# Key maxima through DRAM instead of through TensorE

## What was changed

VectorE writes key_max in the order block, half. TensorE turns one group of ten chunks with one transpose; ScalarE copies the result to key_rows and stores it to DRAM (key_scratch), on its own DMA queue. Each piece's maxima (two rows, or one for the third piece of a chunk) are then read from DRAM with a broadcast to all 128 partitions, 256 or 128 KB written. The loads of chunk 0 are issued in step 16 of stage 1, those of chunk 1 after product 18 of stage 1, all others by ScalarE ahead of an exponential, two pieces ahead, into two buffers in unused parts of `fused`. shift_keys reads SBUF and waits for the load. The splits, the selecting matrix and all spreading matmuls are gone.

```diff
@@ -66,9 +66,10 @@
 MAXIMUM_AT, SECOND_MAXIMUM_AT = (3, 5), (5, 7)
 GROUP = S // 2
 GJ = GROUP * JC
-SPLIT_AT = 11
 GROUP_AT = 14
-THIRD_SPREAD_AT = (2, 4)
+FIRST_MAXIMA_AT = 16
+FIRST_MAXIMA = ((4928, 5440, 5952), (5120, 5632, 6144))
+MAXIMA_AT = 17 * PX
 RESULTS = 3
 Y_SLOTS = 6
 QUARTERS = (2, 3, 0, 1)
@@ -86,6 +87,7 @@
 def build(nc, x_rows, x_keys, x_pos, conv_w, conv_wT, fusion_wT, proj_wT, w1T, w2T, vectors, gamma, bands,
           map_scales, identity, out):
     y_dram = nc.dram_tensor("y_scratch", [OWN, P, CT * POS], F32).ap()
+    key_dram = nc.dram_tensor("key_scratch", [S * TILES, P], F32).ap()
     sig_dram = nc.dram_tensor("sig_scratch", [H2, W2], F32).ap()
 
     with ExitStack() as ctx:
@@ -145,8 +147,7 @@
         chan_max = sb("chan_max", [P, SLOTS, CT])
         rescale = sb("rescale", [P, SLOTS, CT])
         key_max = sb("key_max", [P, S, TILES])
-        key_maxT = sb("key_maxT", [2 * GJ, S // GROUP, C], F32R)
-        select = sb("select", [2 * GJ, GJ], F32R)
+        key_rows = sb("key_rows", [2 * GJ, S // GROUP, P])
         vq_scale = sb("vq_scale", [P, CT])
         vq_hi = sb("vq_hi", [P, CT, C + 2], F32R)
         vq_lo = sb("vq_lo", [P, CT, C + 2], F32R)
@@ -413,8 +413,11 @@
             return max_bank if s >= S - 2 and n == 0 else px_bank
 
 
-        def spread_bank(s, n):
-            return px_bank if s < 3 and (s * PIECES + n) % 2 else max_bank
+        def maxima_of(s, n):
+            width = min(2, JC - 2 * n) * C
+            if s < 2:
+                return fused[:, 1 - s, FIRST_MAXIMA[s][n]:FIRST_MAXIMA[s][n] + width]
+            return fused[:, (s * PIECES + n) % 2, MAXIMA_AT:MAXIMA_AT + width]
 
 
         def fused_of(s):
@@ -655,19 +655,8 @@
 
 
             def key_maxima(s):
-                dve.tensor_reduce(key_max[:, s, :], x_rows_of(s), AX.X, ALU.max).then_inc(keymax_ready, 1)
-
-
-            def split_maxima(g):
-                maxima_of = key_max[:, g * GROUP:(g + 1) * GROUP, :].rearrange("p s (h j) -> p h s j", h=CT)
-                hi, lo = (key_parts[:, g, :, n, :].rearrange("p h (s j) -> p h s j", j=JC) for n in range(2))
-                dve.wait_ge(keymax_ready, (g + 1) * GROUP)
-                for h in range(CT):
-                    dve.tensor_copy(hi[:, h], maxima_of[:, h]).then_inc(parts_ready, 1)
-                for h in range(CT):
-                    dve.wait_ge(parts_ready, 2 * CT * g + h + 1)
-                    dve.tensor_tensor(lo[:, h], maxima_of[:, h], hi[:, h].bitcast(F32), ALU.subtract).then_inc(
-                        parts_ready, 1)
+                dve.tensor_reduce(key_max[:, s, :].rearrange("p (j t) -> p t j", t=CT), x_rows_of(s).rearrange(
+                    "p (t j) c -> p t j c", t=CT), AX.X, ALU.max).then_inc(keymax_ready, 1)
 
 
             def merge(s):
@@ -702,11 +691,14 @@
 
             def shift_keys(s, n):
                 dve.wait_ge(keys_loaded[s % 2], 16 * fills(s, 2))
-                dve.wait_ge(spread, s * PIECES + n + 1)
+                if s < 2:
+                    dve.wait_ge(first_maxima_loaded[s], 16 * PIECES)
+                else:
+                    dve.wait_ge(maxima_loaded[(s * PIECES + n) % 2], 16 * fills((s - 2) * PIECES + n, 2))
                 r = min(2, JC - 2 * n)
                 piece = piece_of(slot4(s % 2), n)
-                dve.tensor_tensor(piece, piece, spread_bank(s, n)[:, 0:r * C].rearrange(
-                    "p (a r c) -> p a r c", a=1, c=C).broadcast_to([P, CT, r, C]), ALU.subtract).then_inc(spread_used, 1)
+                dve.tensor_tensor(piece, piece, maxima_of(s, n).rearrange(
+                    "p (a r c) -> p a r c", a=1, c=C).broadcast_to([P, CT, r, C]), ALU.subtract).then_inc(keys_shifted, 1)
 
             first_tile_maxima()
             maxima(0)
@@ -1082,7 +1071,18 @@
 
             def keep_key_maxima(g):
                 act.wait_ge(maxima_turned, g + 1)
-                act.activation(key_maxT[:, g, :], group_bank[g][0:2 * GJ, 0:C], ACT.Copy).then_inc(key_maxT_ready, 1)
+                act.activation(key_rows[:, g, :], group_bank[g][0:2 * GJ, 0:P], ACT.Copy).then_inc(key_rows_ready, 1)
+                act.wait_ge(key_rows_ready, g + 1)
+                act.dma_start(key_dram[g * 2 * GJ:(g + 1) * 2 * GJ], key_rows[:, g, :]).then_inc(key_stored, 16)
+
+
+            def load_maxima(s, n):
+                r = min(2, JC - 2 * n)
+                first = (s * JC + 2 * n) * CT
+                act.wait_ge(key_stored, 16 * (s // GROUP + 1))
+                loaded = first_maxima_loaded[s] if s < 2 else maxima_loaded[(s * PIECES + n) % 2]
+                act.dma_start(maxima_of(s, n), key_dram[first:first + r * CT].rearrange("(a n) p -> a (n p)", a=1).broadcast_to(
+                    [P, r * C])).then_inc(loaded, 16)
 
             scales(0)
             exponentials(0)
@@ -1096,6 +1096,9 @@
                     high_weights(PRODUCT_AT[s])
                 if s == GROUP_AT:
                     keep_key_maxima(0)
+                if s == FIRST_MAXIMA_AT:
+                    for n in range(PIECES):
+                        load_maxima(0, n)
                 if s == HIGH_AT:
                     act.wait_ge(conv_loaded, 48)
                     act.activation(w_hi[:], wt[:], ACT.Copy).then_inc(w_hi_ready, 1)
@@ -1103,9 +1106,16 @@
             exponentials(S - 1)
             high_expo(S - 1)
 
+            act.wait_ge(product_done, S - 1)
+            for n in range(PIECES):
+                load_maxima(1, n)
+
 
             def exp_keys(s, n):
-                act.wait_ge(spread_used, s * PIECES + n + 1)
+                g = s * PIECES + n
+                act.wait_ge(keys_shifted, g + 1)
+                if 2 * PIECES <= g + 2 < S * PIECES:
+                    load_maxima((g + 2) // PIECES, (g + 2) % PIECES)
                 piece = piece_of(slot4(s % 2), n)
                 act.activation(piece, piece, ACT.Exp).then_inc(keys_exp, 1)
 
@@ -1357,30 +1367,11 @@
 
 
             def turn_key_maxima(g):
-                pe.wait_ge(parts_ready, 2 * CT * (g + 1))
+                pe.wait_ge(keymax_ready, (g + 1) * GROUP)
 
                 pe.wait_ge(bias_steps, 7)
-                for h in range(CT):
-                    last = pe.transpose(group_bank[g][0:2 * GJ, h * P:(h + 1) * P], key_parts[:, g, h].rearrange(
-                        "p n a -> p (n a)").bitcast(F32), ident[:])
-                last.then_inc(maxima_turned, 1)
-
-
-
-            def spread_maxima(s, n):
-                pe.wait_ge(select_ready, 1)
-                pe.wait_ge(key_maxT_ready, s // GROUP + 1)
-                if s < 3:
-
-                    pe.wait_ge(spread_used, max(0, s * PIECES + n - 1))
-                else:
-                    pe.wait_ge(spread_used, s * PIECES + n)
-                for j in range(2 * n, min(2 * n + 2, JC)):
-                    row = s % GROUP * JC + j
-                    last = pe.matmul(spread_bank(s, n)[:, j % 2 * C:(j % 2 + 1) * C],
-                                     select[:, row:row + 1].broadcast_to([2 * GJ, P]), key_maxT[:, s // GROUP, :],
-                                     start=True, stop=True)
-                last.then_inc(spread, 1)
+                pe.transpose(group_bank[g][0:2 * GJ, 0:P], key_max[:, g * GROUP:(g + 1) * GROUP, :].rearrange(
+                    "p s n -> p (s n)"), ident[:]).then_inc(maxima_turned, 1)
 
             pe.wait_ge(small_loaded, 32)
             turn_maxima(0)
@@ -1413,19 +1404,9 @@
                     product_tiles(s, turn_at, spread_at)
                     spread_m(s + 2)
                     last = product_tiles(s, spread_at, TILES)
-                elif s < S - 1:
+                else:
                     pe.wait_ge(expo_ready, expo_parts(s))
                     last = product_tiles(s, 0, TILES)
-                else:
-                    pe.wait_ge(expo_ready, expo_parts(s))
-
-                    for n in range(PIECES):
-                        product_tiles(s, n, n + 1)
-                        spread_maxima(0, n)
-                    for n in range(PIECES):
-                        product_tiles(s, PIECES + 2 * n, PIECES + 2 * n + 2)
-                        spread_maxima(1, n)
-                    last = product_tiles(s, 3 * PIECES, TILES)
                 last.then_inc(product_done, 1)
                 if s in PRODUCT_AT:
                     multiply_weights(PRODUCT_AT[s])
@@ -1481,12 +1462,11 @@
                     pe.wait_ge(conv_used[t], conv_before(s) + 1)
 
                 if s == 0:
-                    pe.wait_ge(key_maxT_ready, 2)
+                    pe.wait_ge(key_rows_ready, 2)
                 if s < S - 2:
                     pe.wait_ge(px_used, 2 * s + n)
                 else:
                     pe.wait_ge(px_used, 2 * s - 1 + n)
-                    pe.wait_ge(spread_used, S * PIECES)
                 if bank_of(s, n) is px_bank:
                     pe.wait_ge(att_exp, len([c for c in GATE_AT if c <= s + 1]))
                 for r in range(2):
@@ -1541,10 +1521,6 @@
```

(34 more changed lines are left out.)

## What the kernel has to compute

```python
v = x.reshape(B, C, N)
key_sm = softmax(v, axis=1)          # over channels: needs max over C for each position
q_sm = softmax(v, axis=2)
vq = einsum('bcn,bdn->bcd', v, q_sm)
out = einsum('bcn,bcd->bnd', key_sm, vq).reshape(B, C, H, W)
out = gamma * out + x
y = einsum('bchw,oc->bohw', out, conv_w) + conv_b
# layer 1: wavelet transform, 1x1 fusion of y, spatial and channel gates, projection, inverse transform, plus y
```

## Where the time went without the edit

| | before |
|---|---|
| time, median of 3 runs (lowest to highest) | 734.13 us (734.01 to 734.51) |
| the profiled execution: its time, its span on the slowest core | 734.1 us, 732.1 us |
| PE busy, DVE, ACT, POOL (share of the span) | 92%, 76%, 52%, 60% |
| PE busy from 20 to 225 us (205 us) | 178.64 us |
| PE busy from 300 to 585 us (285 us) | 285.00 us |
| DVE, ACT, POOL busy from 300 to 585 us | 187.92, 165.21, 145.85 us |
| mean share of the DMA engines busy from 300 to 585 us | 0.58 |
| spreading matmuls (L1380) | 100, median record 282 ns |
| key shifts (L708): busy, idle before them, released by the spreading | 62.0 us, 27.4 us |

### Profiler output for the unedited kernel

The page is one execution under the profiler, slowest core; times in us unless marked ns, Lnnn a source line. Parts: engine busy times, 40 slices in busy tenths (PEclk is TensorE's granted clock), DMA queues, the critical chain, the costliest instruction groups (busy, mean ns, idle before and its releaser), DMA issues.

```text
span 732.1 us, 11751 instructions; the slowest of 8 cores (729.1 to 732.1 us)
## 1 busy us (share of the span) xinstructions
PE 669.9 (92%) x4555; PEld 636.1 (87%) x4555; DVE 558.5 (76%) x858; ACT 384.0 (52%) x520; POOL 438.7 (60%) x170
## 2 busy tenths in 40 slices
PE   0789989979879899999999999999999999889995
PEld 0567778867768799999999999999999999889995
DVE  5899999999996567747473867577675766679987
ACT  1344435444444466564554556655575564376663
POOL 0789988979887665536362635555554633007876
PEclk9999999999999899999999999999999999999998
DMA  8953445334242637746556585557545548335995
GB/s 230 281 150 115 129 116 144 112 104 140 77 143 73 179 110 242 186 151 185 173 154 207 144 252 145 154 161 201 174 131 177 156 145 248 123 134 171 262 359 216
DMA packets 70023, 123.60 MB, mean 169 GB/s; under 512 B 2688, under 2 KB 60688, under 8 KB 66640
## 3 DMA queue, kind: packets, MB, share of 16 engines
q1 hardware_dynamic: 69440, 120.86, 55.1%
q10 hardware_dynamic: 528, 1.98, 1.1%
HBM read 96.61 MB, written 26.23 MB: 168 GB/s over the span
## 4 chain that ended last, share of the span: by engine, by line
PE 70%; DVE 21%; POOL 3%; DMA 3%; issue 2%; ACT 0%; SPq 0%; DVEq 0%; POOLq 0%
PE psum L1440 53%; DVE tile_max L634 10%; PE psum L1349 6%; PE psum L1354 4%; PE psum L1495 2%; DVE chan_max L645 2%; DMA out<-result 2%; PE psum L1380 2%; POOL expo L994 1%; DVE result L931 1%; PE psum L1334 1%; DMA early_rows<-in_x_rows 1%; DVE vqT L679 1%; PE psum L1512 1%; PE psum L1326 1%
## 5 line engine op out<-in xcount | busy, mean ns | idle before, releaser
L1008 POOL TENSOR_TENSOR key_lo<-load_ring,key_hi 128x1024 fp32r<-128x1024 f32 (+1 forms) x57 | 107.9, 1909 | 163.1 <-ACT key_hi L1121 163.1
L1440 PE MATMUL psum<-vq_hi,key_hi 128*128 128x258 f32 x380 | 109.4, 288 | 1.5 <-DVE vq_lo L751 1.5
L1440 PE MATMUL psum<-vq_lo,key_hi 128*128 128x258 f32 x380 | 107.7, 284 | 0.0
L1440 PE MATMUL psum<-vq_hi,key_lo 128*128 128x258 f32 x380 | 107.4, 283 | 0.0
L1440 PE MATMUL psum<-o_hi,g_hi 128*128 128x320 f32 x320 | 102.8, 321 | 0.0
L1440 PE MATMUL psum<-o_lo,g_hi 128*128 128x320 f32 x320 | 98.9, 309 | 0.0
L1440 PE MATMUL psum<-o_hi,g_lo 128*128 128x320 f32 x320 | 98.9, 309 | 0.0
L1014 POOL TENSOR_TENSOR o_lo<-out,o_hi 128x1280 fp32r<-128x1280 f32 x20 | 79.6, 3978 | 29.7 <-ACT o_hi L1129 29.7
L764 DVE RECIPROCAL attn_inv<-psum 128x2 f32<-128x2 f32 x100 | 17.0, 170 | 100.6 <-PE psum L1440 100.4
L768 DVE SCALAR_TENSOR_TENSOR out<-psum,attn_inv,out 128x256 f32<-128x256 f32 x200 | 87.6, 479 | 3.7 <-DVE attn_inv L764 0.2
L708 DVE TENSOR_TENSOR load_ring<-load_ring,psum 128x1024 f32<-128x1024 f32 (+1 forms) x60 | 62.0, 1036 | 27.5 <-PE psum L1380 27.4
(11 more groups left out here) (206 smaller groups left out, 1880.5 us busy)
## 6 DMA issues: line engine op xcount, KB each, us to landing
out<-in_x_pos SPq DMA_DIRECT2D x20, 1280.0 KB, 7.4
load_ring<-in_x_keys SPq DMA_DIRECT2D x20, 1280.0 KB, 8.0
y_scratch<-y_out SPq DMA_DIRECT2D x20, 640.0 KB, 4.8
out<-result SPq DMA_DIRECT2D x19, 640.0 KB, 9.6
load_ring<-in_x_rows SPq DMA_DIRECT2D x8, 1280.0 KB, 7.9
late_rows<-in_x_rows SPq DMA_DIRECT2D x4, 1280.0 KB, 7.5
last_rows<-in_x_rows SPq DMA_DIRECT2D x4, 1280.0 KB, 7.7
load_ring<-y_scratch SPq DMA_DIRECT2D x4, 1280.0 KB, 11.5
```

Of the source, the lines that this page charges most:

```text
L1008: pool.tensor_tensor(piece_of(by_place(key_lo_of(s)), n), piece_of(slot4(s % 2), n), piece_of(by_place(key_hi_of(s)), n).bitcast(F32), ALU ...
L1440: last = pe.matmul(dst, a, x, start=(n == 0), stop=(n == 3 * len(pairs_) - 1))
```

## On the chip

The kernel now needs 4.5% more time.

| | before | after |
|---|---|---|
| time, median of four runs (lowest to highest) | 734.3 us (734.0 to 753.6) | 772.5 us (766.5 to 797.4) |
| the profiled execution: time, span of its slowest core | 734.1 us, 732.1 us | 766.5 us, 764.2 us |
| spans of its eight cores | 729.1 to 732.1 us | 751.8 to 764.2 us |

The ratio is 1.0449, with an interval from 1.0419 to 1.0479: the change made the kernel slower by 4.5%.

A forecast was written before the change was run, and what follows sets the result against it. The prediction took TensorE, busy in all 285 us from 300 to 585 us, to bound the kernel. Its sum was 734.1 - 11.0 (spreads) - 2 (last merge) + 4 (late load) = 725 us, range 720 to 732 us.

The forecast's parts named there:

- Eighteen steps give back 0.61 us each: In the second stage, spreading matmuls leave TensorE: five per step cost 0.61 us, so eighteen steps give back 11.0 us.
- A load takes about 4 us, which fits but for once: Second-stage loads of maxima, two pieces ahead: about 4 us each, fitting the 5.2 us available, except for chunk 3.
- The stall in front of chunk 3: Chunk 3's first exponential stands behind all of keep_y, so VectorE waits before its last shift and TensorE stands some 4 us.
- The last merge starts 2 us earlier: Between the stages, without ten spreads (1.2 us) and with shifts done during the product, the merge starts about 2 us earlier.
- The way to slower that was named: Small loads queue behind 1,280 KB loads, take 7 us, stall eight steps without convolution by 2 us: 741 us; slower had chance 0.09.
- the extra 13 MB slow everything: Rival theory formed after the result, no chance given: added DMA traffic (136.8 against 123.6 MB) slows the kernel as a whole.

## Afterwards

### Why the prediction was wrong

The prediction was 725 us, faster by 9; the kernel took 772.5 us in the median and 766.5 us in the execution that was profiled, against 734. These are times of the slowest core. The variants below are compared by the undisturbed span, the median of a die's four cores, which is 730.2 to 730.5 us for the kernel before and 755.9 us for the changed one. A step is the work on one chunk of positions in the second stage.

**The main cause, which no term of the sum held: the shift's second operand went from PSUM to SBUF.** The prediction costed the shift as unchanged and looked only at what fed it. With both inputs in SBUF it and GpSimd hold each other up: GpSimd's split of the attention output (o_lo, 1,280 elements for each partition) went from 3.98 to 6.39 us, the shift from 1.04 to 1.36 us in the mean, and in two or three of the steps 8, 12 and 16 of every core a 0.18 us operation of VectorE took 2.95 us, until GpSimd was done. The shift alone is not slower: with no GpSimd operation beside it, a shift of two blocks took 1.20 to 1.23 us with either placement. Shown by the operand alone: the kernel before, given an SBUF operand and no load at all, went from 730.2 to 748.7 us; the changed kernel, given a PSUM operand (values left in a bank, not the maxima), from 755.9 to 738.4 us; and with all loads made in good time the two places differ by 22.9 us. So it costs 17.5 to 23 us.

**"Eighteen steps give back 0.61 us each", 11 us in all, because TensorE's matmuls set the length of a step: this step of the prediction failed.** The steps of stage 2 did not shorten: 15.8 us without a convolution and 23.2 us with one, against 15.7 and 23.0. TensorE no longer set their length; it stood before its transposes of the maps, which wait for VectorE, and VectorE now spent 1.93 us on the shift in front of them in place of 1.21. With the operand in PSUM and the loads in good time the same steps took 15.1 and 22.4 us, the 0.6 us of the prediction. Steps 8, 12 and 16, which hold a small sigmoid, grew by 2 us (17.0 to 19.0) in place of shrinking by 0.6. (Eighteen is the number of chunks; step 0 held the matmuls of two, so there are seventeen such steps, and the 11 us are the same.)

**"A load takes about 4 us, which fits but for once": the size was off, and so was the count.** The 256 KB loads took 6.3 us in the median, 8.3 and 10.0 us for the two that the chain of waits went through in step 1, and 11.7 us at most; 4 us had been taken from a broadcast of 640 KB in 6.0 us, as if a smaller load waited less behind other traffic. The 128 KB loads took 3.4 us in the median. The stall in front of chunk 3, put at 4 us, came with a second one in front of chunk 2's last piece, and the step grew from 23.4 to 36.6 us. With the operand in PSUM it was still 35.3 us, so this part is the loads'. The load for the first piece of a later chunk, which the prediction did not look at, is late too: with only the six loads of chunks 2 and 3 made early and the operand in PSUM the kernel stood at 731.0 us, level with before, and with all loads six pieces ahead in place of two at 720.6 us. In the changed kernel late loads cost 12 us (755.9 to 743.5 us), with the operand in PSUM 18 us (738.4 to 720.6 us).

**"The last merge starts 2 us earlier": on half of the cores, and for the same reason not on the others.** Between the stages VectorE shifts chunk 1 and then merges the last product. The merge started at 238.0 to 239.8 us on four cores and at 242.1 to 243.0 us on the other four, against 239.8 to 241.4 us before. On the late four the two shifts in front of it took 3.2 and 2.7 us in place of 1.22 and 0.69, on the early four only the last was held up. With the operand in PSUM it started at 237.2 to 239.0 us (the four cores of the undisturbed die), about the 2 us of the prediction.

**The way to slower that was named** (loads of 7 us that each stall TensorE by 2 us, 741 us) had a mechanism that does cost time, but not the one of the operand. That the extra 13 MB slow everything is refuted as the main cause: they are all still moved at 720.6 us. A part of it may stand: with all loads early and the operand in PSUM, one 1,280 KB load of keys took up to 18.5 us (up to 10.7 us before) and stretched step 3 to 29.4 us in place of 22.4 us.

"SBUF — State Buffer" in the Trainium skill, section "Who interferes with whom", states the rule that was missed, that a VectorE instruction with at most one SBUF input, outside the 2-port perf modes, doesn't contend with GpSimd, and one with two does where GpSimd reads SBUF. The runs agree for the shift: o_lo took 3.8 to 4.15 us beside shifts with a PSUM operand, 5.8 to 6.8 us beside shifts with an SBUF operand. The 0.18 us operation that took 2.95 us has one SBUF input, and no run here shows in which mode it ran. "DMA: Bandwidth & Descriptors" in the Trainium skill, section "Queues, rings and completion order", states that a transfer's semaphore increment on a DMA engine lands only after all earlier writes of that engine, across its queues. The small loads that took 8 to 10 us beside SyncE's large ones agree with that, and as well with plain sharing of the engines; no run here tells the two apart.

What stays open: why the key load that step 3 waits for took 10 to 18.5 us with all loads earlier, and how much of the growth of the spread between the eight cores (3 to 12 us) belongs to each cause.

### What to carry to other kernels

When a change moves an operand between PSUM and SBUF, cost the instruction that reads it anew, and with it every GpSimd instruction that runs beside it; here that cost 17.5 to 23 us, more than the 11 us of TensorE's work that was saved. A transfer that a compute engine waits for in a busy kernel is to be issued by the latency under load (6 to 10 us here), from a point that isn't behind a long piece of another job, and not by the size of the transfer. Before removing work from the engine that sets the pace, look how little slack the next one has: in step 1 of the kernel before, VectorE was done with the maps at 289.3 us and TensorE's transposes of the next ones stood at 290.0 us, and a shift slower by 0.7 to 0.8 us used that up.

### What the runs showed of the hardware

- VectorE's tensor_tensor with two SBUF inputs and GpSimd's tensor_tensor slow each other: GpSimd's 1,280-element operation took 3.8 to 4.15 us in the mean beside shifts with a PSUM operand and 5.8 to 6.8 us beside shifts with an SBUF operand, four kernels each; a shift of 1,024 elements that took 1.20 to 1.23 us alone took up to 3.22 us beside GpSimd in the changed kernel.
- A 16 x 80 tensor_scalar on VectorE, with a single SBUF input, took 2.95 us in place of 0.18 us beside GpSimd's operation and ended 0.06 us after it.
- Broadcasts of 256 KB from DRAM to 128 partitions took 3.1 to 11.7 us beside other traffic, 6.3 us in the median, longer than those of 640 KB (5.0 us in the same trace); those of 128 KB took 2.9 to 10.0 us, 3.4 us in the median.
- TensorE's clock fell to half with each stall of step 1. Busy time of the engines in stretches of the kernel after (us; PE, PEld, DVE, ACT, POOL with instructions; then the granted clock, of which 1.00 is 2.4 GHz and 0.50 is 1.2 GHz, the DMA share and GB/s):

```profile
270.00:277.00 7.00, 2.50 (x17) 2.23 (x16) 1.86 (x2) 3.09 (x5) 3.19 (x2) 0.97 0.42 96
277.00:281.00 4.00, 3.83 (x14) 3.83 (x15) 1.89 (x1) 1.74 (x5) 4.00 (x2) 0.50 0.00 0
...
287.00:297.00 10.00, 2.48 (x21) 2.27 (x19) 0.29 (x1) 2.04 (x3) 0.00 (x0) 0.83 0.88 288
297.00:303.00 6.00, 4.85 (x22) 4.88 (x23) 3.36 (x10) 1.86 (x3) 2.19 (x1) 0.50 0.55 200
```

  TensorE was busy for 2.5 of 7 and 2.5 of 10 us, and in the 4 and 6 us that followed it had half its clock. The 42 convolution matmuls after the first stall took 9.32 us, 222 ns each, against 148 ns for matmuls of the same shape in steady steps (24 in 3.55 us). A stall costs more than its own length. The third line also shows what the 10.0 us load was waiting among: 288 GB/s, the fullest stretch of the four.
